# Gates, raw context and weights: moving three kinds of loads in a two-layer conditioned transformer kernel

## The chip, the cores and the metric

The kernel runs on one core of a Trainium2 chip. The metric is the device time of one execution, in microseconds (us). The engines are named as the profile names them: PE (TensorE, matrix products), PEld (its weight loads), DVE (VectorE), ACT (ScalarE), POOL (GpSimd) and SP (SyncE, which here only issues DMAs and waits).

## What is computed

The input is 64 sequences of 128 tokens with 256 features (`x`), a context of the same shape (`ctx_1024`) and one conditioning vector for each sequence. Three attention blocks with 16 heads follow each other, and then an MLP. Cut to what matters here:

```python
# block 0: cross-attention, both inputs normalised and modulated
xq, xkv = ada_ln(x, cond), ada_ln(ctx, cond)
x = x + attend(xq @ Wq, xkv @ Wkv) @ Wp
# block 1: self-attention on the modulated, normalised x, with a gate
x = x + g_sa * (attend(qkv of (ln(x) * (1 + sc_sa) + sh_sa)) @ sa_proj_w + b)
# block 2: cross-attention; keys and values come from the RAW context
x = x + attend(ln(x) @ q_w, ctx @ kv_w) @ ca_proj_w + b
# MLP with a gate
x = x + g_ff * (gelu((ln(x) * (1 + sc_ff) + sh_ff) @ fc1_w) @ fc2_w + b)
```

All products are in float32. Softmax is taken over 128 keys, with the row maximum subtracted.

## The kernel before

One task is one sequence `n` (B = 64) in one of three blocks `l`. The order is written out by hand as a pipeline of 207 slots (`SLOTS`): a sequence starts every 3 slots (`STEP`), and a block starts 5 slots after the one before it (`PERIOD`). In every slot each engine runs one piece of each stage, for different sequences: b projects q and k (L810) and v (L818); c computes the scores for the row maximum (L795); d computes them again transposed, with the maximum folded in as a 17th row (L837), and attends (L874); n copies the attention and divides; a projects out (L825), adds the residual and normalises (L861 transposes the result). So three slots make a period that repeats, with these differences:

- **slot 3n+1** (here "the fc1 slot") also runs the MLP's first product (L890),
- **slot 3n+2** ("the fc2 slot") also runs its second product (L900), and in it PE transposes the raw context of the next sequence (L855) into `Y1`, which ACT copies to `crT` (L510),
- **slot 3n** ("the short slot") has no MLP work, and PE transposes the normalised inputs in it (L847).

`crT` has 5 buffers, since a context is transposed at slot 3n-1 and used by block 2 at slot 3n+11. The semaphores `tc_done` and `tc_copied` order this; PE also waits for `tc_copied` in `attend`, because attention uses `Y1` too.

SP issues nearly all DMAs, in program order, and waits before many of them. In each slot these are: the ones row of k (L352), then, when ACT has copied q and k to SBUF (L533), four copies that spread q and k to the layout of the products (`pad_q` L340 and L341, `pad_k` L347 and L348, 480 KB in all), which the scores of the next slot (L795) wait for; then the maximum goes out to DRAM (`store_max`, L359) and, once it has landed, is read back into the 17th row (`pad_max`, L364). Inputs are loaded in the fc1 slot (L319, L320), the result is stored at the end of the fc2 slot (L375). `load_gate` (L370) broadcasts one row of 4 x 256 gate values from DRAM to all 128 partitions (512 KB) at the beginning of the short slot, behind L352 and ahead of `pad_q`. A gate is first read by POOL at slot 3n+5 (L461). POOL issues the moves of the attention sums (L467, L468) and the later weights (L413): block 1's four weights at slot 3, block 2's at slots 6 to 9, and the MLP's in four transfers of 512 KB at slots 10 to 13. PE waits for them at slots 6, 11 and 16.

Of the kernel before, what the change touches and what calls it, by code (L numbers as in the profile page):

```python
# [24 lines left out]
P = 128  # L25
D = 256
# [85 lines left out]
def build(nc, a, out):  # L112
    with ExitStack() as ctx:
# [41 lines left out]
        c_in = ring(2, "c_in", [P, D])  # L155
        crT = ring(5, "crT", [P, KT, P])
        xb = ring(6, "xb", [P, D])
# [67 lines left out]
        t0_done = sem("t0_done")  # L225
        tc_done = sem("tc_done")
        t0_copied = sem("t0_copied")
        tc_copied = sem("tc_copied")
        o_gated = sem("o_gated")
# [7 lines left out]

        xc_loaded = sems("xc_loaded", 2)
        gate_loaded = sems("gate_loaded", 5)
        y_stored = sems("y_stored", 2)  # L240
# [50 lines left out]
        N_W0 = 16 * 4  # L291
        N_W = 16 * 4

        (EXP_COND, COND_PLUS_1, COND_INVERTED, SILU_READY, SILU_TRANSPOSED, SILU_COPIED) = range(1, 7)
# [16 lines left out]
        def _(sp):  # L311
# [49 lines left out]
            def pad_max(slot, n, l):  # L361
# [3 lines left out]
                             max_dram[slot % 2].rearrange("(c g) q -> g c q", g=G)[:, 0:C4]).then_inc(m_padded[l], 16)  # L365

            def load_gate(n):
                after(sp, y_gated, n - 4)
                after(sp, xb_ready[2], n - 4)
                sp.dma_start(gate[n % 5][:, :, :].rearrange("p r d -> p (r d)"),  # L370
                             gates_dram[n:n + 1, :].to_broadcast([P, 4 * D])).then_inc(gate_loaded[n % 5], 16)
# [5 lines left out]
            for slot in range(SLOTS):  # L377
                if task_b(slot - 1):
                    pad_ones(*task_b(slot - 1))
                if slot == 3:  # L380
                    store_gates()
                if single(3, slot) is not None:
                    load_gate(single(3, slot))
                n = single(1, slot)
                if n is not None and n + 2 < B:
                    sp.wait_ge(tc_done, n + 1)
                    sp.wait_ge(in_h_ready, n + 1)
                    sp.wait_ge(xb0_ready, n + 1)
                    load_inputs(n + 2)
                if task_b(slot):  # L390
                    pad_q(slot, *task_b(slot))
                    pad_k(slot, *task_b(slot))
                if task_c(slot):
                    store_max(slot, *task_c(slot))
                    pad_max(slot, *task_c(slot))
                if task_fc2(slot) is not None:
                    store(task_fc2(slot))
# [4 lines left out]
        def _(pool):  # L402
# [12 lines left out]
            def load_weights(slot):  # L415

                fc1, fc2 = a["L1_xcond_fc1_w"], a["L1_xcond_fc2_w"]
                if slot == 0:
                    load_weight(w_o[0][:, :, :], weight_loads[3][1], wo0_loaded)
                if slot == 3:  # L420
                    pool.wait_ge(m_padded[0], 16)
                    for tile, ap in weight_loads[4:8]:
                        load_weight(tile[:, :, :], ap, w1_loaded)
                if 6 <= slot < 10:
                    tile, ap = weight_loads[slot + 2]
                    load_weight(tile[:, :, :], ap, w2_loaded)
                if 10 <= slot < 12:
                    t = slot - 10
                    load_weight(w_fc1[:, t:t + 1, :], fc1[t * P:(t + 1) * P, :], wfc_loaded)
                if 12 <= slot < 14:  # L430
                    t = 4 * (slot - 12)
                    load_weight(w_fc2[:, t:t + 4, :], fc2[t * P:(t + 4) * P, :], wfc_loaded)

# [50 lines left out]
        def _(act):  # L484
# [21 lines left out]

            def context_copy(n):
                act.wait_ge(tc_done, n + 1)
                after(act, v_done[2], n - 4)
                nc.scalar.copy(flat(crT[n % 5][:, :, :]), Y1[:, 0:D]).then_inc(tc_copied, 1)  # L510

            def transposed_copy(slot, n, l):
# [49 lines left out]

            context_copy(0)
            for slot in range(SLOTS):
                if task_n(slot):
                    attention_copy(slot - 1, *task_n(slot))
                if task_b(slot):
                    kq_copy(slot, *task_b(slot))
                if task_i(slot + 1) is not None:
                    context_copy(task_i(slot + 1))  # L570
                if task_d(slot):
                    exps(slot, *task_d(slot))
                if task_i(slot) is not None:
                    inputs_copy(slot, task_i(slot))
                if task_fc1(slot) is not None:
                    gelu(task_fc1(slot), 0)
                    gelu(task_fc1(slot), 1)
                if task_a(slot) and task_a(slot)[1] != 1:
                    transposed_copy(slot, *task_a(slot))
# [153 lines left out]
        def _(pe):  # L733
# [64 lines left out]
            def project_kq(slot, n, l):  # L798
# [5 lines left out]
                if l == 2:  # L804
                    pe.wait_ge(tc_copied, n + 1)
                y0_free(slot)
                for c0, w, tile in ((0, w_q[l], src), (D, w_k[l], (cT, src, crT[n % 5])[l])):
                    for m in range(KT):
# [5 lines left out]
            def project_v(slot, n, l):  # L814
                y2_free(slot)
                src = (cT, xT[(slot - 1) % 2], crT[n % 5])[l]
                for t in range(KT):
                    last_op = nc.tensor.matmul(Y2[:, 0:D], src[:, t, :], w_v[l][:, t, :], start=t == 0, stop=t == KT - 1)  # L818
                last_op.then_inc(v_done[l], 1)
# [30 lines left out]

            def transpose_context(slot, n):
                pe.wait_ge(xc_loaded[n % 2], 32 * (n // 2 + 1))
                after_task(pe, att_copied, last(task_d, slot - 1))
                for t in range(KT):
                    last_op = nc.tensor.transpose(Y1[:, t * P:(t + 1) * P], c_in[n % 2][:, t * P:(t + 1) * P], ident)  # L855
                last_op.then_inc(tc_done, 1)

            def transpose_x(slot, n, l):
# [5 lines left out]
            def attend(slot, n, l):  # L864
                pe.wait_ge(v_copied[l], n + 1)
                after_task(pe, att_copied, last(task_d, slot - 1))
                if last(task_i, slot + 1) is not None:
                    pe.wait_ge(tc_copied, last(task_i, slot + 1) + 1)
                for e, done in ((0, exp_a_done), (1, exp_b_done)):
# [33 lines left out]

            transpose_context(-1, 0)
            for slot in range(SLOTS):
# [13 lines left out]
                if slot == 16:  # L919
                    pe.wait_ge(wfc_loaded, N_W)  # L920
                if task_c(slot):
# [6 lines left out]
                if task_a(slot):  # L928
                    project_out(slot, *task_a(slot))
                if task_i(slot + 1) is not None:  # L930
                    transpose_context(slot, task_i(slot + 1))
                if task_b(slot) and slot % STEP != 0:
# [61 lines left out]
```

## Time and profile before

| what | value |
|---|---|
| median of 3 runs | 1972.71 us (1967.52 to 1978.34) |
| the profiled execution | 1969.15 us |
| its span (first to last instruction) | 1967.3 us |
| PE busy | 1869.7 us, 95% |
| DVE, ACT, POOL busy | 1470.7, 1291.1, 578.2 us |
| granted PE clock, mean | 0.978 of full speed |

The three runs differ by 10.8 us, 0.5%. The span is the profiled execution less 1.85 us around it. Busy shares are means over the whole span; the first 150 us fill the pipeline and the last 120 us drain it, and in both PE is busy less and its granted clock falls at times.

### The profile page before, as it was taken

The numbers are of one execution on the slowest core, as the hardware profiler recorded it, in microseconds if no ns is written. First come the engines' busy times: TensorE is split into PE (matmuls) and PEld (weight loads), VectorE is DVE, ScalarE is ACT, GpSimd is POOL, SyncE is SP. The second block draws the span as 40 slices with busy tenths as digits, with TensorE's granted clock in tenths as the row PEclk, the third lists the DMA queues.
The fourth block names the chain that finished last, engine by engine and source line by source line (L and its number), as shares of the span: only waits on it lengthen the run. The fifth ranks groups of instructions, "written<-read, shape, count | busy, mean of one in ns | idle before, by whom it ended". The sixth has DMA issues, their size and how long they took to land.

```text
span 1967.3 us, 61472 instructions
## 1 busy us (share of the span) xinstructions
PE 1869.7 (95%) x23882; PEld 1600.4 (81%) x23882; DVE 1470.7 (75%) x2584; ACT 1291.1 (66%) x2751; POOL 578.2 (29%) x986
## 2 busy tenths in 40 slices
PE   5789999999999999999999999999999999999986
PEld 5578888888888888888888888888888888888865
DVE  3567877777777777787787787778878887877642
ACT  2357766766766766767776776667677766766642
POOL 2222333223323232232233333233332333332210
PEclk9789999999999999999999999999999999999978
DMA  5343333333333333333333333333333333333210
GB/s 184 106 135 95 106 115 97 93 109 95 95 109 98 97 105 98 96 109 100 93 108 113 100 98 107 101 97 107 113 101 93 106 110 99 104 107 95 71 37 25
DMA packets 188127, 198.04 MB, mean 101 GB/s; under 512 B 49921, under 2 KB 170689, under 8 KB 187713
## 3 DMA queue, kind: packets, MB, share of 16 engines
q1 hardware_dynamic: 174256, 164.46, 27.6%
q0 software_dynamic: 13584, 29.65, 4.3%
q8 instruction: 194, 3.18, 0.7%
q14 instruction: 93, 0.75, 0.1%
HBM read 61.10 MB, written 11.80 MB: 37 GB/s over the span
## 4 chain that ended last, share of the span: by engine, by line
PE 89%; DMA 4%; issue 2%; DVE 2%; ACT 1%; SPq 1%; POOL 0%; ACTq 0%; DVEq 0%; POOLq 0%
PE ps_y L810 20%; PE ps_y L890 13%; PE ps_y L900 12%; PE ps_x L837 10%; PE ps_y L874 9%; PE ps_y L825 8%; PE ps_y L818 7%; PE ps_x L795 6%; DMA qp<-q 3%; PE ps_y L861 2%; PE ps_y L847 1%; DVE nm L646 1%; PE ps_y L855 1%; SPq L340 0%; ACT q L533 0%
## 5 line engine op out<-in xcount | busy, mean ns | idle before, releaser
L646 DVE TENSOR_REDUCE nm<-ps_x 128x16 f32<-128x2048 f32 x192 | 439.9, 2291 | 119.2 <-PE ps_x L795 119.0
L541 ACT ACTIVATE prob<-ps_x 128x1024 f32<-128x1024 f32 x384 | 372.4, 1022 | 200.6 <-PE ps_x L837 200.6
L638 DVE RECIPROCAL rsum<-o_sum 128x256 f32<-128x256 f32 x192 | 334.9, 1744 | 19.0 <-DMA o_sum<-att 19.0
L467 POOL DMA_DIRECT2D o_sum<-att x192 | 110.7, 576 | 717.7 <-ACT o_sum L551 703.9
L533 ACT ACTIVATE q<-ps_y,cols 128x128 f32<-128x128 f32 x384 | 120.0, 364 | 251.3 <-PE ps_y L810 251.3
L890 PE MATMUL ps_y<-mlpT,w_fc 128*128 128x128 f32 x2048 | 266.0, 285 | 0.9 <-ACT mlpT L490 0.9
L890 PEld LDWEIGHTS ps_y<-mlpT,w_fc 128*128 128x128 f32 x2048 | 248.5, 198 | 9.3 <-ACT mlpT L490 1.3
L900 PE MATMUL ps_y<-w_fc,hT 128*128 128x256 f32 x1024 | 248.0, 386 | 1.9 <-ACT hT L559 1.5
L837 PEld LDWEIGHTS ps_x<-qp,kp 17*128 17x128 f32 x6144 | 193.0, 189 | 69.6 <-issue 69.5
L837 PE MATMUL ps_x<-qp,kp 17*128 17x128 f32 x6144 | 229.9, 287 | 5.6 <-DVE nm L646 2.6
L810 PE MATMUL ps_y<-xT,w_q 128*128 128x128 f32 x1536 | 227.4, 292 | 4.0 <-ACT cT L490 2.9
L452 POOL TENSOR_TENSOR rstd<-ve,eps_pow 128x1 f32<-128x1 f32 x192 | 107.5, 560 | 411.0 <-DVE ve L677 411.0
L874 PE MATMUL ps_y<-prob,v 128*32 128x128 f32 x6144 | 209.6, 277 | 1.1 <-ACT prob L541 1.0
L900 PEld LDWEIGHTS ps_y<-w_fc,hT 128*128 128x128 f32 x1024 | 184.6, 190 | 30.1 <-ACT hT L559 1.9
L810 PEld LDWEIGHTS ps_y<-xT,w_q 128*128 128x128 f32 x1536 | 190.7, 195 | 19.4 <-issue 5.5
L825 PE MATMUL ps_y<-w_o,oT 128*128 128x256 f32 x768 | 202.3, 387 | 3.9 <-DVE oT L641 3.9
L550 ACT COPY att<-ps_y 128x512 f32<-128x512 f32 x192 | 117.9, 614 | 122.2 <-PE ps_y L874 122.2
L874 PEld LDWEIGHTS ps_y<-prob,v 128*32 128x32 f32 x6144 | 156.4, 110 | 42.4 <-issue 33.2
L683 DVE TENSOR_SCALAR hn<-xres,mv,rstd 128x256 f32<-128x256 f32 x192 | 79.4, 413 | 133.7 <-POOL rstd L452 133.7
L795 PEld LDWEIGHTS ps_x<-kp,qp 16*128 16x128 f32 x3072 | 104.2, 187 | 88.4 <-issue 68.0
L795 PE MATMUL ps_x<-kp,qp 16*128 16x128 f32 x3072 | 129.4, 284 | 47.2 <-issue 20.5
L559 ACT ACTIVATE hT<-ps_y,cols 128x128 f32<-128x128 f32 x512 | 139.5, 381 | 12.3 <-PE ps_y L890 11.6
(89 smaller groups left out, 2807.0 us busy)
## 6 DMA issues: line engine op xcount, KB each, us to landing
gate<-gates_scratch SPq DMA_DIRECT2D x64, 512.0 KB, 3.9
qp<-q SPq DMA_DIRECT2D x192, 128.0 KB, 2.2
kp<-k SPq DMA_DIRECT2D x192, 128.0 KB, 2.2
o_sum<-att POOLq DMA_DIRECT2D x384, 64.0 KB, 2.2
qp<-q SPq DMA_DIRECT2D x192, 112.0 KB, 2.3
kp<-k SPq DMA_DIRECT2D x192, 112.0 KB, 2.3
x_in<-in_x SPq DMA_DIRECT2D x64, 128.0 KB, 2.1
c_in<-in_ctx SPq DMA_DIRECT2D x64, 128.0 KB, 2.4
```

What stands on the lines that cost most here:

```text
L541: nc.scalar.activation(prob[:, :, 2 * e:2 * e + 2, :], x_of[:, :, 2 * e:2 * e + 2, :], ACT.Exp, scale=SCALE).then_inc(done[l], 1)
L559: last_op = nc.scalar.activation(hT[:, m, :], src[:, j * P:(j + 1) * P], ACT.Gelu_apprx_tanh, bias=cols[:, FC1B + m:FC1B + m + 1])
L638: nc.vector.reciprocal(flat(rsum[:, :, :]), o_and_sum[:, 1, :]).then_inc(sum_inverted[l], 1)
L646: nc.vector.tensor_reduce(nm[slot % 2][:, 0:H].rearrange("p (c g) -> p g c", g=G), x_of, AX.X, ALU.max, negate=True).then_inc(max_done[l], 1)
L795: last_op = nc.tensor.matmul(x_of[:, g, c, :], qp[l][r, c, :], kp[l][r, c, :], start=True, stop=True)
L810: last_op = nc.tensor.matmul(Y0[:, c0 + m * P:c0 + (m + 1) * P], w[:, t, m * P:(m + 1) * P], tile[:, t, :], start=t == 0, stop=t == KT - 1)
L818: last_op = nc.tensor.matmul(Y2[:, 0:D], src[:, t, :], w_v[l][:, t, :], start=t == 0, stop=t == KT - 1)
L825: last_op = nc.tensor.matmul(Y3[:, 0:D], oT[(slot - 1) % 2][:, t, :], w_o[l][:, t, :], start=t == 0, stop=t == KT - 1)
L837: last_op = nc.tensor.matmul(x_of[:, g, c, :], kp[l][r, c, :].bitcast(F32), qp[l][r, c, :].bitcast(F32), start=True, stop=True)
L874: last_op = nc.tensor.matmul(Y1[32 * g:32 * g + 32, c0:c0 + P], flat(v[l][:, 8 * t + 2 * g + e, :, :]), prob[:, g, 2 * e + t, :], start=Tr ...
L890: last_op = nc.tensor.matmul(dst[:, j * P:(j + 1) * P], w_fc1[:, t, m * P:(m + 1) * P], mlpT[:, t, :], start=t == 0, stop=t == KT - 1)
L900: last_op = nc.tensor.matmul(Y0[:, 0:D], hT[:, m, :], w_fc2[:, m, :], start=m == 0, stop=m == MT - 1)
```

## The change

Four edits. (1) The raw context is given a second time as a DRAM input `ctx_T`, transposed by layout on the host; SP loads it (L370 of the new file, 128 KB, rows of 512 bytes) at slot 3n+8 straight into `crT`, which then needs 2 buffers. The transposes on PE (L855), the copies on ACT (L510) and their semaphores go. (2) `load_gate` moves from the beginning of slot 3n+3 to slot 3n+4, behind that slot's `pad_max`. (3) Block 1's weights come in two pairs, at slots 0 and 2; the first MLP weight and half of block 2's come at slot 3, the other half at slots 5 and 6. (4) The second MLP weight comes in four quarters at slots 8 to 11.

```diff
-        crT = ring(5, "crT", [P, KT, P])
+        crT = ring(2, "crT", [P, KT, P])
...
+            def load_context(n):
+
+                after(sp, v_done[2], n - 1)
+                sp.dma_start(crT[n % 2][:, :, :], a["ctx_T"][n].rearrange("(t p) q -> p t q", p=P)).then_inc(crT_loaded[n % 2], 16)
+
...
-                if single(3, slot) is not None:
-                    load_gate(single(3, slot))
+                if single(8, slot) is not None:
+                    load_context(single(8, slot))
                 n = single(1, slot)
                 if n is not None and n + 2 < B:
-                    sp.wait_ge(tc_done, n + 1)
                     sp.wait_ge(in_h_ready, n + 1)
                     sp.wait_ge(xb0_ready, n + 1)
                     load_inputs(n + 2)
...
                     pad_max(slot, *task_c(slot))
+                if single(4, slot) is not None:
+                    load_gate(single(4, slot))
                 if task_fc2(slot) is not None:
...
                 if slot == 0:
                     load_weight(w_o[0][:, :, :], weight_loads[3][1], wo0_loaded)
+                    for tile, ap in weight_loads[4:6]:
+                        load_weight(tile[:, :, :], ap, w1_loaded)
+                if slot == 2:
+                    pool.wait_ge(s_done[0], 1)
+                    for tile, ap in weight_loads[6:8]:
+                        load_weight(tile[:, :, :], ap, w1_loaded)
                 if slot == 3:
                     pool.wait_ge(m_padded[0], 16)
-                    for tile, ap in weight_loads[4:8]:
-                        load_weight(tile[:, :, :], ap, w1_loaded)
-                if 6 <= slot < 10:
-                    tile, ap = weight_loads[slot + 2]
+                    for t in range(KT):
+                        load_weight(w_fc1[:, t:t + 1, :], fc1[t * P:(t + 1) * P, :], wfc_loaded)
+                    for tile, ap in weight_loads[8:10]:
+                        load_weight(tile[:, :, :], ap, w2_loaded)
+                if slot in (5, 6):
+                    tile, ap = weight_loads[slot + 5]
                     load_weight(tile[:, :, :], ap, w2_loaded)
-                if 10 <= slot < 12:
-                    t = slot - 10
-                    load_weight(w_fc1[:, t:t + 1, :], fc1[t * P:(t + 1) * P, :], wfc_loaded)
-                if 12 <= slot < 14:
-                    t = 4 * (slot - 12)
-                    load_weight(w_fc2[:, t:t + 4, :], fc2[t * P:(t + 4) * P, :], wfc_loaded)
+                if slot in (8, 9, 10, 11):
+                    t = 2 * (slot - 8)
+                    load_weight(w_fc2[:, t:t + 2, :], fc2[t * P:(t + 2) * P, :], wfc_loaded)
...
-            def context_copy(n):
-                act.wait_ge(tc_done, n + 1)
-                after(act, v_done[2], n - 4)
-                nc.scalar.copy(flat(crT[n % 5][:, :, :]), Y1[:, 0:D]).then_inc(tc_copied, 1)
...
                 if l == 2:
-                    pe.wait_ge(tc_copied, n + 1)
+                    pe.wait_ge(crT_loaded[n % 2], 16 * (n // 2 + 1))
...
-            def transpose_context(slot, n):
-                pe.wait_ge(xc_loaded[n % 2], 32 * (n // 2 + 1))
-                after_task(pe, att_copied, last(task_d, slot - 1))
-                for t in range(KT):
-                    last_op = nc.tensor.transpose(Y1[:, t * P:(t + 1) * P], c_in[n % 2][:, t * P:(t + 1) * P], ident)
-                last_op.then_inc(tc_done, 1)
...
             def attend(slot, n, l):
                 pe.wait_ge(v_copied[l], n + 1)
                 after_task(pe, att_copied, last(task_d, slot - 1))
-                if last(task_i, slot + 1) is not None:
-                    pe.wait_ge(tc_copied, last(task_i, slot + 1) + 1)
...
+    give("ctx_T", np.asarray(inputs["ctx_1024"]).transpose(0, 2, 1))
```

SP's order from the fc1 slot's read-back to the end of the fc2 slot, in the repeating part, before (the last row is the first copy of the short slot; `qp`, `kp` are the spread q and k, `max_scratch` the maximum in DRAM, the names in brackets the semaphores waited for):

```order
L364 DMA qp_1<-max_scratch0 4x4x128 [waits q_padded1,m_stored1]
L352 DMA kp_0<-ones_row 4x512 [waits k_padded0]
L340 DMA qp_2<-q32_1 128x256 [waits st_done2,q_copied2]
L341 DMA qp_2<-q32_1 112x256
L347 DMA kp_2<-k32_1 128x256 [waits st_done2,k_copied2]
L348 DMA kp_2<-k32_1 112x256
L359 DMA max_scratch1<-nmT_1 4x32x32 [waits m_padded2,mt_ready0]
L364 DMA qp_0<-max_scratch1 4x4x128 [waits q_padded0,m_stored0]
L375 DMA out_x<-y_0 128x256 [waits y_ready]
L352 DMA kp_2<-ones_row 4x512 [waits k_padded2]
L370 DMA gate_4<-gates_scratch 128x1024 [waits xb_ready2,y_gated]
L340 DMA qp_1<-q32_0 128x256 [waits st_done1,q_copied1]
```

The same stretch of SP's order now, from behind the fc1 slot's read-back (here `load_gate` is L375, `load_context` L370 and the store L380):

```order
L375 DMA gate_3<-gates_scratch 128x1024 [waits xb_ready2,y_gated]
L352 DMA kp_0<-ones_row 4x512 [waits k_padded0]
L370 DMA crT_1<-in_ctx_T 128x2x128 [waits v_done2]
L340 DMA qp_2<-q32_1 128x256 [waits st_done2,q_copied2]
L341 DMA qp_2<-q32_1 112x256
L347 DMA kp_2<-k32_1 128x256 [waits st_done2,k_copied2]
L348 DMA kp_2<-k32_1 112x256
L359 DMA max_scratch1<-nmT_1 4x32x32 [waits m_padded2,mt_ready0]
L364 DMA qp_0<-max_scratch1 4x4x128 [waits q_padded0,m_stored0]
L380 DMA out_x<-y_0 128x256 [waits y_ready]
L352 DMA kp_2<-ones_row 4x512 [waits k_padded2]
L340 DMA qp_1<-q32_0 128x256 [waits st_done1,q_copied1]
```

The gate has left the place ahead of the short slot's q and k, and stands with the new context load some five issues ahead of the fc2 slot's.

PE's order in the fc2 slot, before:

```order
L810 MATMUL ps_y0<-crT_2,w_k_2 128x128 x4
L825 MATMUL ps_y3<-w_o_0,oT_0 128x256 [waits t_copied1,o_ready0]
L825 MATMUL ps_y3<-w_o_0,oT_0 128x256
L855 MATMUL ps_y1<-consts,c_in_0 128x128 [waits att_copied2,xc_loaded0]
L855 MATMUL ps_y1<-consts,c_in_0 128x128
L818 MATMUL ps_y2<-w_v_2,crT_2 128x256 [waits gelu_done]
```

and now:

```order
L813 MATMUL ps_y0<-crT_0,w_k_2 128x128 x4
L828 MATMUL ps_y3<-w_o_0,oT_0 128x256 [waits t_copied1,o_ready0]
L828 MATMUL ps_y3<-w_o_0,oT_0 128x256
L821 MATMUL ps_y2<-w_v_2,crT_0 128x256 [waits gelu_done]
L821 MATMUL ps_y2<-w_v_2,crT_0 128x256
```

Two transposes are gone, and nothing has taken their place. Written out in full, with loads, products and the instructions that only wait, PE's program has 49,623 instructions before and 49,114 now; one period has 773 of them before (744 loads and products, 29 waits) and 765 now (740 and 25).

POOL's order at slots 10 to 12, before:

```order
L413 DMA w_fc1<-in_L1_xcond_fc1_w 128x1024
L452 TENSOR_TENSOR rstd_1<-ve_1,eps_pow 128x1
L461 TENSOR_TENSOR xb_2<-xres_1,gate_2 128x256
L413 DMA w_fc1<-in_L1_xcond_fc1_w 128x1024
L467 DMA o_sum_1<-att_1 64x256
L468 DMA o_sum_1<-att_1 64x256
L445 TENSOR_TENSOR xb_4<-x_in_0,rows 128x256
L413 DMA w_fc2<-in_L1_xcond_fc2_w 128x4x256
```

and now:

```order
L419 DMA w_fc2<-in_L1_xcond_fc2_w 128x2x256
L463 TENSOR_TENSOR rstd_1<-ve_1,eps_pow 128x1
L472 TENSOR_TENSOR xb_2<-xres_1,gate_2 128x256
L419 DMA w_fc2<-in_L1_xcond_fc2_w 128x2x256
L478 DMA o_sum_1<-att_1 64x256
L479 DMA o_sum_1<-att_1 64x256
L456 TENSOR_TENSOR xb_4<-x_in_0,rows 128x256
```

Three transfers of 512 KB have become two of 256 KB here.

## Rows read from the trace of the kernel before

**Rows 1.** The page: PE's busy time, the chain by engine, the DMA queues.

```profile
PE 1869.7 (95%) x23882; PEld 1600.4 (81%) x23882; DVE 1470.7 (75%) x2584; ACT 1291.1 (66%) x2751; POOL 578.2 (29%) x986
...
q8 instruction: 194, 3.18, 0.7%
...
PE 89%; DMA 4%; issue 2%; DVE 2%; ACT 1%; SPq 1%; POOL 0%; ACTq 0%; DVEq 0%; POOLq 0%
```

**Rows 2.** The chain in order of time (start, us, what), fc2 slot to short slot.

```profile
918.64 0.22 PE ps_y L855 x2
...
932.08 1.01 PE ps_y L874 x32
933.09 0.09 issue
```

**Rows 3.** Timeline of SP: start and duration of the gate's issue, once in a period.

```profile
167.66 0.39 SPq L370 DMA_DIRECT2D gate<-gates_scratch  x1
...
310.43 0.38 SPq L370 DMA_DIRECT2D gate<-gates_scratch  x1
...
840.65 0.38 SPq L370 DMA_DIRECT2D gate<-gates_scratch  x1
...
1469.11 0.38 SPq L370 DMA_DIRECT2D gate<-gates_scratch  x1
...
1725.74 0.38 SPq L370 DMA_DIRECT2D gate<-gates_scratch  x1
...
1841.68 0.38 SPq L370 DMA_DIRECT2D gate<-gates_scratch  x1
```

**Rows 4.** Timeline of SP, the short slot of a long period, from the gate on.

```profile
428.50 0.38 SPq L370 DMA_DIRECT2D gate<-gates_scratch  x1
...
432.02 1.88 SPq L347 DMA_DIRECT2D kp<-k  x1
433.95 0.59 SPq L348 DMA_DIRECT2D kp<-k  x1
```

**Rows 5.** Timeline of SP, an fc2 slot; then one clean period from its fc1 slot on.

```profile
421.51 1.69 SPq L347 DMA_DIRECT2D kp<-k  x1
...
912.81 0.57 SPq L364 DMA_DIRECT2D qp<-max_scratch  x1
...
920.31 0.59 SPq L348 DMA_DIRECT2D kp<-k  x1
...
926.72 0.38 SPq L370 DMA_DIRECT2D gate<-gates_scratch  x1
928.98 0.52 SPq L340 DMA_DIRECT2D qp<-q  x1
...
930.24 0.55 SPq L347 DMA_DIRECT2D kp<-k  x1
930.84 0.60 SPq L348 DMA_DIRECT2D kp<-k  x1
```

**Rows 6.** Timeline of PE: scores after a short slot, then after an fc2 slot.

```profile
436.32 0.67 PE L795 MATMUL ps_x<-kp,qp 16*128 16x128 f32 x16 [1.45 <-issue]
...
925.64 0.67 PE L795 MATMUL ps_x<-kp,qp 16*128 16x128 f32 x16
```

**Rows 7.** DMAs of the clean short slot, 928 to 933.2 us: KB, us to landing.

```profile
kp<-k SPq DMA_DIRECT2D x1, 112.0 KB, 2.3
```

**Rows 8.** The page's DMA issues: count, KB each, median us to landing.

```profile
gate<-gates_scratch SPq DMA_DIRECT2D x64, 512.0 KB, 3.9
...
c_in<-in_ctx SPq DMA_DIRECT2D x64, 128.0 KB, 2.4
```

**Rows 9.** Timeline of PE while the pipeline fills, with idle time in brackets.

```profile
48.00 1.12 PE L795 MATMUL ps_x<-kp,qp 16*128 16x128 f32 x16 [5.85 <-DMA qp<-q]
...
116.92 0.67 PE L795 MATMUL ps_x<-kp,qp 16*128 16x128 f32 x16 [2.54 <-DMA qp<-q]
117.53 2.08 PE L810 MATMUL ps_y<-xT,w_q 128*128 128x128 f32 x8
...
127.22 1.16 PE L810 MATMUL ps_y<-xT,w_q 128*128 128x128 f32 x8
```

More of the change, by code:

```diff
@@ L225, in build @@
         t0_done = sem("t0_done")
-        tc_done = sem("tc_done")
         t0_copied = sem("t0_copied")
-        tc_copied = sem("tc_copied")
         o_gated = sem("o_gated")
@@ L238, in build @@
         xc_loaded = sems("xc_loaded", 2)
+        crT_loaded = sems("crT_loaded", 2)
         gate_loaded = sems("gate_loaded", 5)
@@ L292, in build @@
         N_W = 16 * 4
+        N_WFC = 16 * (KT + 4)
         (EXP_COND, COND_PLUS_1, COND_INVERTED, SILU_READY, SILU_TRANSPOSED, SILU_COPIED) = range(1, 7)
@@ L561, in gelu @@
                 last_op.then_inc((gelu_a_done, gelu_done)[half], 1)
-            context_copy(0)
             for slot in range(SLOTS):
@@ L568, in _ @@
                     kq_copy(slot, *task_b(slot))
-                if task_i(slot + 1) is not None:
-                    context_copy(task_i(slot + 1))
                 if task_d(slot):
@@ L804, in project_kq @@
                 if l == 2:
-                    pe.wait_ge(tc_copied, n + 1)
+                    pe.wait_ge(crT_loaded[n % 2], 16 * (n // 2 + 1))
                 y0_free(slot)
-                for c0, w, tile in ((0, w_q[l], src), (D, w_k[l], (cT, src, crT[n % 5])[l])):
+                for c0, w, tile in ((0, w_q[l], src), (D, w_k[l], (cT, src, crT[n % 2])[l])):
                     for m in range(KT):
@@ L815, in project_v @@
                 y2_free(slot)
-                src = (cT, xT[(slot - 1) % 2], crT[n % 5])[l]
+                src = (cT, xT[(slot - 1) % 2], crT[n % 2])[l]
                 for t in range(KT):
@@ L902, in fc2 @@
                     last_op.then_inc(fc2_done, 1)
-            transpose_context(-1, 0)
             for slot in range(SLOTS):
@@ L919, in _ @@
                 if slot == 16:
-                    pe.wait_ge(wfc_loaded, N_W)
+                    pe.wait_ge(wfc_loaded, N_WFC)
                 if task_c(slot):
@@ L929, in _ @@
                     project_out(slot, *task_a(slot))
-                if task_i(slot + 1) is not None:
-                    transpose_context(slot, task_i(slot + 1))
                 if task_b(slot) and slot % STEP != 0:
```

## The prediction, made before the changed kernel ran

> **What bounds the kernel now.** I read the page first: PE is busy 95% of the span and makes up 89% of the chain that ended last, so a PE instruction taken away counts in full unless something else is about to end last [rows 1]. Then the chain in order of time over one period: it is PE from end to end, with one short gap before the scores that follow the short slot [rows 2]. That gap of 0.09 us is the place to watch. The short slot has no MLP work, and in it SP's four copies of q and k, issued in one burst, must land before the next scores: the last copy is issued at 930.84 and lands 2.3 us later, at 933.14 [rows 5, 7]; PE ends its attention at 932.08 + 1.01 = 933.09 [rows 2]. PE bounds the period, but in the short slot the q and k path is level with it to 0.1 us and has no slack. Behind the fc2 slot it has: the last copy at 920.31 would be there by 922.6, and the scores begin at 925.64 [rows 5, 6].
>
> Third, the gate's issue, which comes once a period and so is a clock of the loop [rows 3]. Between 167.66 and 1841.68 us there are 58 periods: 1674.0 / 58 = 28.86 us each. Between 1469.11 and 1725.74 there are 9: 28.51 each. Between 310.43 and 840.65 there are 18: 29.46 each. So a period is either clean (28.5) or long, long ones come in stretches, and over the steady part they cost 1674.0 - 58 x 28.51 = 20.4 us: 18 x 0.95 = 17.0 in the first stretch, 115.94 - 4 x 28.51 = 1.9 in the last four periods, 1.5 elsewhere.
>
> Fourth, a long period in detail: SP's third copy takes 1.88 us to issue in place of 0.55 [rows 4, 5], the fourth goes out 5.45 us after the gate and not 4.12, and PE stands idle for 1.45 us before the next scores [rows 6].
>
> **What makes a period long.** The change supposes that the gate's 512 KB, issued 2.3 us ahead of q, is in the way. In the clean period the gate goes out just as far ahead (926.72, q at 928.98), and k still lands in 2.3 us [rows 5, 7]. And the same copy is held for 1.69 us in an fc2 slot at 421.51, with no gate near [rows 5]; that costs nothing there, thanks to the slack. So I look for something that drifts against the loop. The queue named "instruction" moved 194 packets and 3.18 MB [rows 1], 16.4 KB each; PE's program has 49,623 instructions, 256 for each packet. I take these packets to be PE's instruction fetches, one each time PE passes 256 instructions, and SP's issue to be held when one falls into its burst. A period has 773 PE instructions, 3 x 256 + 5, so the three fetches move 5 instructions earlier in each period and come round again after 51. The long stretches begin at 310 and at 1726 us, 49 periods apart [rows 3]: that is the support for this reading, and it is a reading, not a row. In numbers: let p be the place of the period's first fc1 product in PE's program, modulo 256. The 18 long periods are those with p from 179 over 255 to 8.
>
> **The change part by part.**
>
> *The transposes on PE.* Two in each fc2 slot, 0.22 us on the chain [rows 2]. There are 64 pairs; 59 lie on the chain, and the first few wait beside other things while the pipeline fills. 59 x 0.22 = 13.0 us saved. In a long period it is saved too, since it lies in another slot than the stall. ACT's 64 copies are off the path: nothing. The new wait, PE on the context at slot 3n+11, has its load issued three slots (28 us) ahead: nothing.
>
> *The context's DMA.* 64 loads of 128 KB on SP's queue, one issue of about half a microsecond each, at the beginning of the fc2 slot. The nearest row is the plain context, 128 KB, landing in 2.4 us [rows 8]. What stands behind it are that slot's q and k, which have 3 us of slack: nothing. At worst the slack is used up and 0.2 us a period reach PE (12 us).
>
> *The gate.* In the short slot one issue of 0.38 us goes, at a time when SP waits for q anyway: nothing. At the new place it is issued behind the fc1 slot's read-back, so near 913.4 in the clean period shown, and lands 3.9 us later, at 917.3 [rows 5, 8], ahead of the fc2 slot's four copies, the last of which goes out at 920.31. The ones row and the context stand behind it in SP's queue; the ones row is read more than a slot later. POOL reads the gate in the fc2 slot, behind that slot's normalisation, and the residual that needs POOL's sum comes five slots later. So the move costs nothing; what it gains is the question.
>
> A rule of the Trainium skill speaks for the gain: the page "DMA: Bandwidth & Descriptors", section "Queues, rings and completion order", says that on each DMA engine the descriptors of one issuer are consumed in ring order, so q and k would queue behind the gate. By that rule every period should suffer, and the move would take out all of the 20.4 us. The rows say otherwise: a clean period lands k in 2.3 us behind a gate [rows 5, 7] and has only 0.09 us to gain [rows 2].
>
> *The long periods after the change.* A period now has 765 PE instructions, 3 x 256 - 3. The fetches therefore move 3 instructions later each period, and the cycle is 85 periods. Counting through the changed program, p starts at 113, falls to 2, goes on from 255 and ends at 195: it lies in the bad range from the 36th to the 59th period, 24 in all. If a hit costs what it costs now, 24 x 0.95 = 22.8 us; with some 2 us elsewhere, 24.8 against 20.4 now: 4.4 us lost. Bounds: zero, if hits cost nothing without the gate (20.4 gained); and 24 x 1.45, the whole idle time of [rows 6], = 34.8 (14.4 lost). I take the middle, since the hold at 421.51 without a gate was about as long as the one with it.
>
> *The weights while the pipeline fills.* PE idles 5.85 us before 48.00, where gate and inputs stand right ahead of q and k; without the gate I expect about 1 us less. Before 116.92 it idles 2.54 us, with 512 KB loads of POOL in flight, and then runs at the low clock: eight products in 2.08 us against 1.16 at 127.22 [rows 9]. Now those loads are 256 KB, none is issued at slot 12, and no gate goes ahead of q: about 1.5 us back in idle time, and 1.6 in clock if it stays up. Against it, slots 2 and 3 get more: 512 KB beside the maximum's first round trip, and 1.5 MB where there was 1 MB, perhaps 1 us. Net 3 us saved; bounds 7 saved and 3 lost.
>
> **The sum.** Against the profiled execution: 1969.15 - 13.0 - 3.0 + 4.4 = 1957.6 us. The median of the runs is 3.6 us above that execution, and runs scatter by 0.5%; I put 1960.
>
> **The rivals.**
> *A, the gate was the cause.* Then all long periods go: 1969.15 - 13 - 3 - 20.4 = 1933 us, and half of it gives 1943. For it: the stalled burst follows the gate in all 18 long periods of the first stretch. Against it: it does so in all clean ones too, and a hold occurs without a gate.
> *B, the time hides elsewhere.* If the q and k path or another engine ends last once PE is shorter, the 13 us don't come, and the loss of 4.4 stays: 1969 - 3 + 4 = 1970. Against it: the chain, and the fc2 slot's slack. The change would then do what it says and show nothing.
> *C, slower.* The bad range of p may be wider than where I saw it, since SP's bursts and the new loads shift. Price: up to 1.45 us for each further period, in the short slot [rows 6]. It ends above +0.5% once long periods cost 13 + 3 + 20.4 + 9.9 = 46 us, that is 32 of them at 1.45; all 58 would give 1969.15 - 16 - 20.4 + 84 = 2017 us.
>
> **Chances.** Forecast 0.55, within 1950 to 1969; A in whole or in part 0.25; B 0.13; C 0.07. A measurement of this kernel tells about 0.5% (9.9 us) from no change, so the line for "faster" is 1962.8. Nearly all of A and some three quarters of the forecast lie below it: faster 0.65. Same 0.28, from the rest of both and from B; slower 0.07. For 8 in 10 the range takes in A's half-way case and B: 1936 to 1971.
>
> **What would show it.** PE's L855 and ACT's L510 gone, PE busy about 14 us less. A clean period of 28.29 us instead of 28.51. No long periods at 300 to 850 us; long ones from about 1130 us to the end of the steady part. If A is right, there are none at all; if they sit where they sat, my reading of the fetches is wrong. A wait of PE for `crT`, or of POOL for the gate, would make the "nothing" terms wrong.

## The result and the profile after

| what | before | after |
|---|---|---|
| median of 4 runs | 1973.12 us (1967.52 to 1978.34) | 1950.74 us (1948.80 to 1953.35) |
| the profiled execution | 1969.15 us | 1953.35 us |
| its span | 1967.3 us | 1951.5 us |

The ratio of the times is 0.9883, 95% interval [0.9855, 0.9912]: 22.4 us by the medians. The profiled execution of before was its second fastest and that of after its slowest, so the two profiles show only 15.8 us of it.

The page of after, the lines that answer to [rows 1] and [rows 8] (busy time and count of each engine; the queue of the instruction fetches; the chain; the gate's issues):

```profile
PE 1862.3 (95%) x23754; PEld 1594.5 (82%) x23754; DVE 1470.6 (75%) x2584; ACT 1270.8 (65%) x2687; POOL 579.6 (30%) x988
...
q8 instruction: 192, 3.15, 0.7%
...
PE 91%; issue 2%; DVE 2%; DMA 2%; ACT 1%; SPq 0%; POOL 0%; ACTq 0%; DVEq 0%; POOLq 0%
...
gate<-gates_scratch SPq DMA_DIRECT2D x64, 512.0 KB, 4.0
```

128 products are gone, and PE is still what bounds the kernel. The chain in order of time shows the fc2 slot without its two transposes, and the short slot with the same small gap as in [rows 2]:

```profile
912.13 1.01 PE ps_y L868 x32
913.14 0.07 issue
...
926.29 0.87 PE ps_y L828 x4
927.16 0.86 PE ps_y L821 x4
928.02 1.10 PE ps_x L840 x32
```

The most telling view is the busy time by stretch (width, busy time of PE, PEld, DVE, ACT and POOL with instruction counts, granted clock, share of the DMA engines, GB/s). Before:

```profile
300.00:850.00 550.00, 530.35 (x6946) 454.71 (x6945) 428.43 (x745) 376.56 (x802) 165.49 (x280) 1.00 0.33 100
1300.00:1800.00 500.00, 495.44 (x6502) 425.07 (x6501) 399.31 (x704) 353.19 (x752) 155.59 (x264) 1.00 0.34 103
```

After:

```profile
300.00:850.00 550.00, 545.74 (x7158) 468.39 (x7157) 442.49 (x775) 383.80 (x810) 171.17 (x290) 1.00 0.35 108
1300.00:1800.00 500.00, 484.39 (x6366) 415.75 (x6364) 394.18 (x686) 340.29 (x721) 152.44 (x259) 1.00 0.35 105
```

PE's idle time is width less busy. Between 300 and 850 us it fell from 19.7 to 4.3 us; between 1300 and 1800 us it rose from 4.6 to 15.6. The long periods did not go; they moved to the other end of the run. They look as they did in [rows 4] and [rows 6]. SP's timeline of after around the fc2 slot and the short slot of one of them, and PE's scores behind it:

```profile
1523.65 0.39 SPq L375 DMA_DIRECT2D gate<-gates_scratch  x1
...
1529.20 1.90 SPq L347 DMA_DIRECT2D kp<-k  x1
...
1539.50 1.53 SPq L347 DMA_DIRECT2D kp<-k  x1
```

```profile
1534.90 0.67 PE L798 MATMUL ps_x<-kp,qp 16*128 16x128 f32 x16
1543.40 0.67 PE L798 MATMUL ps_x<-kp,qp 16*128 16x128 f32 x16 [1.06 <-issue]
```

The gate was issued at 1523.65, two slots earlier, and landed in about 4 us. It was done 10 us before the short slot's burst, and the third copy of that burst is still held for 1.53 us. The same hold in the fc2 slot (1529.20) costs PE nothing.

To take the span apart I use the start of PE's transposes of the inputs, one group in each period. After:

```profile
143.91 0.66 PE L850 MATMUL ps_y<-consts,in_hn 128*128 128x128 f32 x4
...
1307.04 0.66 PE L850 MATMUL ps_y<-consts,in_hn 128*128 128x128 f32 x4
...
1801.20 0.66 PE L850 MATMUL ps_y<-consts,in_hn 128*128 128x128 f32 x4
```

Before:

```profile
142.70 0.66 PE L847 MATMUL ps_y<-consts,in_hn 128*128 128x128 f32 x4
...
1816.78 0.66 PE L847 MATMUL ps_y<-consts,in_hn 128*128 128x128 f32 x4
```

That is 58 periods: 1674.1 us before, 1657.3 now. The commonest period is 28.46 before and 28.24 now, so:

| part of the span | before | after | difference |
|---|---|---|---|
| fill of the pipeline | 142.7 | 143.9 | +1.2 |
| 58 clean periods | 1650.7 | 1637.9 | -12.8 |
| what long periods add | 23.4 | 19.4 | -4.0 |
| drain | 150.5 | 150.3 | -0.2 |

### The profile page after: what moved, and what is told of

Its sections match the earlier page's. It is cut to its first block, busy times and chain, and to the rows that moved or that the text cites. A ratio compares the mean times of both kernels' runs of the same rounds, so it can differ in the third digit from the quotient of the medians.

```text
span 1951.5 us, 60904 instructions
## 1 busy us (share of the span) xinstructions
PE 1862.3 (95%) x23754; PEld 1594.5 (82%) x23754; DVE 1470.6 (75%) x2584; ACT 1270.8 (65%) x2687; POOL 579.6 (30%) x988
## 4 chain that ended last, share of the span: by engine, by line
PE 91%; issue 2%; DVE 2%; DMA 2%; ACT 1%; SPq 0%; POOL 0%; ACTq 0%; DVEq 0%; POOLq 0%
PE ps_y L813 20%; PE ps_y L884 13%; PE ps_y L894 12%; PE ps_x L840 10%; PE ps_y L868 9%; PE ps_y L828 8%; PE ps_y L821 8%; PE ps_x L798 6%; PE ps_y L857 3%; DMA qp<-q 2%; PE ps_y L850 2%; DVE nm L649 1%; PE ps_x L748 0%; DVE rsum L641 0%; SPq L340 0%
## 5 line engine op out<-in xcount | busy, mean ns | idle before, releaser
L641 DVE RECIPROCAL rsum<-o_sum 128x256 f32<-128x256 f32 x192 | 334.7, 1743 | 15.8 <-DMA o_sum<-att 15.7
L565 ACT ACTIVATE hT<-ps_y,cols 128x128 f32<-128x128 f32 x512 | 139.5, 381 | 12.8 <-PE ps_y L884 12.0
```

The source lines that it names most:

```text
L565: last_op = nc.scalar.activation(hT[:, m, :], src[:, j * P:(j + 1) * P], ACT.Gelu_apprx_tanh, bias=cols[:, FC1B + m:FC1B + m + 1])
L641: nc.vector.reciprocal(flat(rsum[:, :, :]), o_and_sum[:, 1, :]).then_inc(sum_inverted[l], 1)
```

## The experiments

All compare with the kernel before, whose median in these sets of runs was 1972.3 to 1973.3 us. Below, the clean period of a kernel is its commonest one, and the "excess" is its 58 periods less 58 times the clean one, in its profiled execution; a period is long from 0.3 us above the clean one.

### Do the fetches make a period long? Four kernels that park them

A wait on a semaphore that has long been reached holds nothing up, but counts as an instruction of PE (two waits written one after the other make one: the 114 of the shifted kernel below added 57 to its PE program). Six such waits in each fc1 slot make a period of 768 = 3 x 256 PE instructions, so the fetches no longer drift. The number of waits at the start sets where they stand: with 2 + 2 + 2, away from all bursts of SP's copies; with 64 + 64 + 64, inside them. Edit to the changed kernel (the number N is 2 or 64):

```diff
+            for _ in range(N):
+                pe.wait_ge(cond_loaded, N_COND)
...
+                for _ in range({5: N, 8: N}.get(slot, 0)):
+                    pe.wait_ge(cond_loaded, N_COND)
+                if task_fc1(slot) is not None:
+                    for _ in range(6):
+                        pe.wait_ge(cond_loaded, N_COND)
```

Parked outside the bursts:

> The changed kernel with 3 more PE instructions in each period (768 = 3 x 256; they are waits that are long satisfied) and 3 more ahead of slot 9, so that the period's first fc1 product stands at 119 modulo 256 in every period. Fetch theory (SP's burst in the short slot is held when PE passes a multiple of 256 instructions in it): no long period at all, 28.24 us each plus at most 0.1 for the waits; the 19.4 us that long periods cost in the profile of after go: 1953.4 - 19.4 = 1934 us, up to 1940 with the waits. Rival (long periods come from the traffic itself, at times of their own): as many long periods as after, 1948 to 1955 us.

Parked inside them:

> The same 3 waits in each period, but 96 more PE instructions ahead of slot 9 in place of 3, in stretches in which PE idles; the fc1 product stands at 212 modulo 256 in every period. Fetch theory: every period is long, by 0.83 us (the mean of the 17 long ones in a row of after) to 1.0 us: 58 x 0.9 = 52 us over the run parked at 119, so about 1986 us, up to 5 more for the waits at the beginning. Rival: within 5 us of the run parked at 119.

Both again with the gate's load at its old place, ahead of the short slot's copies:

```diff
+                if single(3, slot) is not None:
+                    load_gate(single(3, slot))
                 if single(8, slot) is not None:
                     load_context(single(8, slot))
...
-                if single(4, slot) is not None:
-                    load_gate(single(4, slot))
```

> As the run parked at 119, but with the gate load back at its old place, at the beginning of the short slot ahead of q and k. Fetch theory: the gate alone costs nothing, within 3 us of the run parked at 119 (periods of 28.24 to 28.3 us). Gate theory (its 512 KB ahead of q and k hold them up): 0.95 us in each of 58 periods, 55 us more.

> Parked at 212, with the gate load at its old place. Fetch theory: every period long; if the gate makes a hit dearer, it shows here: before, a long period cost 1.0 us, after 0.83, so up to 0.2 x 58 = 12 us above the run parked at 212 with the new place. Gate theory: as the run parked at 119 with the old place.

| kernel | median | ratio to before | excess | long periods |
|---|---|---|---|---|
| parked outside | 1945.60 | 0.9868 [0.9844, 0.9892] | 3.8 | 4 |
| parked inside | 2029.11 | 1.0300 [1.0269, 1.0330] | 84.6 | 58 |
| outside, gate at old place | 1950.42 | 0.9893 [0.9872, 0.9914] | 6.6 | 6 |
| inside, gate at old place | 2051.29 | 1.0404 [1.0367, 1.0441] | 100.0 | 57 |

The clean period of these four is put at 28.47 us, the commonest of the kernel parked outside; the two parked inside have none of their own. The fetches' place decides, as expected, and both rivals are out: parked inside is not within 5 us of parked outside, and the gate's old place does not cost 55 us. But all four sizes were missed. The waits in the periods cost more than the 0.1 us that I allowed for each period (1945.6 us in place of 1934 to 1940), a long period costs 1.46 us in the kernel parked inside, not 0.9 (2029.1 us in place of about 1986), and the gate's old place costs 4.8 and 22.2 us, not up to 3 and 12.

Two kernels with the same work, loads and gate differ by 83.5 us for the place at which the fetches stand. Parked inside, the kernel is slower than the one before. SP's timeline of that kernel, one short slot; then PE's:

```profile
169.05 0.52 SPq L340 DMA_DIRECT2D qp<-q  x1
169.62 0.60 SPq L341 DMA_DIRECT2D qp<-q  x1
170.32 1.72 SPq L347 DMA_DIRECT2D kp<-k  x1
172.08 0.60 SPq L348 DMA_DIRECT2D kp<-k  x1
```

```profile
174.67 0.67 PE L800 MATMUL ps_x<-kp,qp 16*128 16x128 f32 x16 [1.51 <-DMA kp<-k]
175.27 1.77 PE L815 MATMUL ps_y<-xT,w_q 128*128 128x128 f32 x8
176.84 1.91 PE L815 MATMUL ps_y<-cT,w_k 128*128 128x128 f32 x8
```

The third copy is held for 1.72 us, and PE idles 1.51. Behind that the eight products take 1.77 and 1.91 us; at the full clock eight took 1.16 [rows 9]. So a hit sometimes costs twice: the wait, then a few microseconds at the lower clock. The view of the DMA queues, from 168.5 to 173 us of this kernel, has one packet of PE's program in the burst, and the copy lands in 3.3 us:

```profile
q8 instruction: 1, 0.02, 2.2%
...
kp<-k SPq DMA_DIRECT2D x1, 128.0 KB, 3.3
```

The same view of the kernel parked outside, over a short slot's burst (936.3 to 938.9 us), has no line of queue 8, and the copy lands in 2.1 us:

```profile
q1 hardware_dynamic: 288, 0.26, 33.7%
q0 software_dynamic: 22, 0.02, 2.9%
q14 instruction: 1, 0.01, 1.1%
...
kp<-k SPq DMA_DIRECT2D x1, 128.0 KB, 2.1
```

I then put the start of every packet of queue 8 beside every burst of four copies whose first issue lies between 150 and 1790 us. A burst counts as held when its four issues take over 2.8 us together (2.26 is usual). What separates the bursts is how far behind their first issue a fetch starts: no held burst has it nearer than 0.5 us or farther than 2.5. The two right columns ask the same of the short slot's burst alone, in each of the 58 periods, and count the long periods.

| kernel | fetch 0.5 to 2.5 us behind: held / bursts | otherwise: held / bursts | short slot, fetch so: long / periods | short slot, otherwise: long / periods |
|---|---|---|---|---|
| before | 34 / 50 | 0 / 120 | 19 / 19 | 4 / 39 |
| after | 71 / 91 | 0 / 82 | 22 / 22 | 3 / 36 |
| parked outside | none | 0 / 172 | none | 4 / 58 |
| parked inside | 95 / 145 | 0 / 19 | 58 / 58 | none |
| all twelve kernels of this text | 581 / 811 | 0 / 1232 | 245 / 247 | 41 / 449 |

With the fetch 1 to 2 us behind, 352 of 398 bursts are held. The kernel parked outside has its fetches 3.6 us and more behind the first issue, when the four are through. So in these twelve traces there is no hold without a fetch at that distance, and with one in the short slot nearly every period is long; the parked kernels show that moving the one moves the other. In the kernel before, such periods hold 19.6 of the 23.4 us of excess, and in after 18.0 of 19.4. The long periods without such a fetch have no held burst in the short slot; the four of the kernel parked outside begin within 6 us of long ones of the shifted kernel below (at 424, 709, 1308 and 1338 us; there at 425, 709, 1303 and 1332). What makes them stays open, and so does the mechanism by which the fetch holds up SP.

### Moving the fetches without parking them

The same waits at the start only, 38 + 38 + 38 of them, and none in the periods: the drift stays 3 instructions a period, but starts 57 later, which moves the late stretch behind the end of the run.

```diff
+            for _ in range(38):
+                pe.wait_ge(cond_loaded, N_COND)
...
+                for _ in range({5: 38, 8: 38}.get(slot, 0)):
+                    pe.wait_ge(cond_loaded, N_COND)
```

> The changed kernel with 57 PE instructions (waits that are long satisfied) ahead of slot 9 and none in the periods, so that p, the place of the period's first fc1 product modulo 256, runs from 170 down to 252 and stays out of the bad range nearly to the end. Fetch theory: the stretch of long periods from 1307 us on is gone, clean periods of 28.24 us, and with the three waits a period saved the run is below the one parked at 119: 1935 to 1941 us. Rival (the late stretch belongs to the time in the run or to the traffic): the stretch stays, 1950 us or more.

Measured: 1935.37 us (1931.15 to 1938.25), ratio 0.9808 [0.9787, 0.9830]: faster than both kernels, 15.4 us below the changed one by the medians. The late stretch has gone, PE's idle time in it is 4.8 us, not 15.6:

```profile
1300.00:1800.00 500.00, 495.22 (x6530) 425.16 (x6528) 401.01 (x702) 350.65 (x744) 156.15 (x264) 1.00 0.35 107
```

6 periods are long, the excess is 5. It came in as expected (1935 to 1941 us). It is 10.2 us below the kernel parked outside, and its clean period is the shorter one, 28.24 us against 28.47: 13 us in 58 periods. That is the price of the waits and not of the place of the fetches: the shifted kernel too has periods with the fetch 3.7 to 4.3 us behind the short slot's burst, as nearly all parked ones are, and most of them take 28.23 or 28.24 us.

### What each part of the change is worth

The transposes alone (gate and weights' loads as before):

> One edit alone: the raw context by DMA in place of the transposes; the gate at its old place, the weights as before. PE's instructions in a period are 765 as in after, so the long periods move late as in after. Theory: 12.8 us from the transposes; hits cost 0.2 to 0.7 us more each than in after, so 1955 to 1963 us. Rival (the gate's move made the gain): 1968 us or more.

The change with only the gate's load put back (the diff is the one above):

> The changed kernel with only the gate put back at the beginning of the short slot. Theory: the gate makes a hit dearer (parked at 212 it was 22 us in 58 periods, some 0.4 us a hit) and a clean period dearer by 0.05 us: 23 hits x 0.4 + 3 = 12 us above after, 1958 to 1965 us. If the gate did nothing: 1951.

The change with only the weights' loads put back:

> The changed kernel with only the weights' loads put back to their old slots. Prediction on record: 3 us dearer than after (bounds 7 dearer, 3 cheaper). Since PE's position in its program at slots 5 to 13 is the same as in after, fetches hit the same bursts and the difference is the weights' alone: 1949 to 1957 us, with the fill up to the short slot at slot 15 ending at 141 to 148 us where after has 143.9.

The kernel before, with only the gate's load moved:

```diff
-                if single(3, slot) is not None:
-                    load_gate(single(3, slot))
...
+                if single(4, slot) is not None:
+                    load_gate(single(4, slot))
```

> The kernel before with its gate alone moved behind the read-back of the slot after; PE's program and so the place of the fetches are those of before. Theory (gate makes each hit dearer by about 0.5 us, nothing otherwise): before had 23 long periods, 23 x 0.5 = 12 us less, 1958 to 1963, with the long periods in the same places (300 to 850 us) at 0.5 us each, not 1.0. Rival (gate is no part of it): 1973, long periods as before. Rival (gate alone is the cause of the long periods): none left, 1950 or less.

The shifted kernel with the gate's load put back:

> The shifted kernel with the gate issued at its old place, ahead of the short slot's q and k. Theory (the gate costs nothing in a clean period and about half a microsecond more in each period in which an instruction fetch falls into SP's burst): the shifted kernel had 6 long periods, so 6 x 0.5 = 3 us are added, and a few tenths of a microsecond in the fill: 1936 to 1942. Rival (the gate in the way of q and k costs the same 14 us wherever the fetches fall, as between the changed kernel and the one with its gate put back): 1949 to 1950. If the later place of the gate is also what the fill gains from, up to 4 us more.

| kernel | median (range) | ratio to before | clean period | excess | fill |
|---|---|---|---|---|---|
| transposes only | 1962.95 (1961.01 to 1964.75) | 0.9950 [0.9932, 0.9968] | 28.24 | 29.9 | 143.4 |
| gate put back | 1964.92 (1956.04 to 1965.44) | 0.9954 [0.9935, 0.9973] | 28.24 | 36.1 | 139.1 |
| weights put back | 1953.86 (1944.97 to 1960.16) | 0.9889 [0.9857, 0.9921] | 28.24 | 25.6 | 146.9 |
| gate only | 1966.49 (1961.69 to 1971.26) | 0.9966 [0.9941, 0.9990] | 28.46 | 23.5 | 141.8 |
| shifted, gate put back | 1941.30 (1938.38 to 1944.25) | 0.9842 [0.9802, 0.9882] | 28.24 | 7.8 | 139.9 |

All but the gate only came in within what I had expected of them.

**The transposes.** They alone give 10.4 us by the medians. In the profiled pair they give 5.6: 0.22 us in each of 58 periods, 12.8 us, less 6.5 that long periods add with the new drift (29.9 against 23.4), less 0.7 in the fill.

**The gate.** Six pairs of kernels differ in its place alone. The later place is faster in all of them: by 6.8 us (before), 5.9 (shifted), 4.8 (parked outside), 9.1 (weights as before), 14.2 (the change), 22.2 (parked inside). My expectation for the gate alone, 1958 to 1963 with hits of half the size, was missed (a hit: a period whose short slot's burst a fetch meets as above). Here is the view by stretch of that kernel, gate moved and all else as before:

```profile
300.00:850.00 550.00, 531.08 (x6939) 455.55 (x6939) 427.66 (x745) 376.61 (x800) 165.35 (x280) 1.00 0.32 99
```

The long periods sit where they sat, and PE idles 18.9 us in this stretch against 19.7. A hit costs 1.01 us in the mean with the gate moved (22 of them) and 1.03 before (19). So the gate is not what made them long.

It is not free in the other periods either. The mean of the periods that are not long is higher with the gate ahead of q and k in all five pairs that have such periods: 28.52 against 28.48 (before), 28.29 against 28.24 (the change), 28.27 against 28.25 (weights as before), 28.29 against 28.25 (shifted), 28.54 against 28.50 (parked outside). That is 0.03 to 0.05 us a period, 2 to 3 us over 58, which the commonest period does not show. It is a part of the 5 to 7 us of the three smallest gains; the rest lies in fill, drain and the spread of the runs, which one profile each does not separate.

The largest gap among the kernels that are not parked is the changed kernel with the gate put back:

```profile
1300.00:1800.00 500.00, 479.75 (x6194) 413.31 (x6195) 382.66 (x667) 332.70 (x705) 148.13 (x251) 0.98 0.34 103
```

The granted clock is 0.98 in this stretch, where after has 1.00. Six of the long periods there take 31.0 to 31.7 us. One of them on PE's timeline, and SP's issues before it:

```profile
1488.41 0.67 PE L798 MATMUL ps_x<-kp,qp 16*128 16x128 f32 x16 [1.62 <-DMA qp<-q]
1489.01 1.28 PE L813 MATMUL ps_y<-xT,w_q 128*128 128x128 f32 x8
1490.09 1.92 PE L813 MATMUL ps_y<-cT,w_k 128*128 128x128 f32 x8
```

```profile
1480.42 0.38 SPq L375 DMA_DIRECT2D gate<-gates_scratch  x1
...
1483.94 2.09 SPq L347 DMA_DIRECT2D kp<-k  x1
```

The idle time before the scores is longer than in after (1.62 against 1.06 us), and then PE runs at the lower clock for a few microseconds: eight products take 1.92 us, where eight take 1.16 at the full one [rows 9]. This period is 31.42 us long, 3.2 more than a clean one; a hit in before and after costs 0.8 to 1.0 in the mean. But the gate ahead is neither needed nor enough for it. Periods above 30.5 us are there in 6 cases with the gate put back, 3 with the transposes alone and 22 parked inside with the old place, but also in 17 parked inside with the new place, 2 with the weights put back and 1 with the gate only; before, after, the two shifted kernels and the two parked outside have none. The one of the kernel with the gate only, whose gate is moved:

```profile
405.07 0.67 PE L795 MATMUL ps_x<-kp,qp 16*128 16x128 f32 x16 [1.24 <-DMA qp<-q]
405.67 2.02 PE L810 MATMUL ps_y<-xT,w_q 128*128 128x128 f32 x8
```

The six periods hold 18.1 of the 36.1 us of excess that this kernel has in place of 19.4, so six drops of the clock make up most of the step. That the gate brought them about is argued from one profile each, and from the medians, which are lower with the gate moved in all six pairs; it is not shown.

**The weights' loads.** With them as before the change takes 3.1 us longer by the medians, and the fill is 3.0 us longer in the profiles. Yet with the gate put back the new loads do not help (1964.92 against 1962.95 with the transposes alone). The fills of these kernels lie between 139 and 147 us, that of the changed kernel with the gate put back being 4.9 us shorter than that of after, and the intervals overlap. 3 us is a fair reading of one pair; it is not established.

## Why the prediction was right, and where it was not

It forecast 1960 us within 1936 to 1971, and the median is 1950.74: on the right side and inside the range, 9 us below the forecast. There is luck in the number: for the profiled execution I had summed up 1957.6 and 1953.35 came, but the term of the long periods was off by 8.4 us one way and that of the fill by 4.2 the other.

- **PE bounds the period; each transpose counts in full: right.** 13.0 us were forecast, 12.8 came (28.46 to 28.24 us in 58 periods). The forecast that PE would be busy 14 us less was wrong: 1869.7 to 1862.3 is 7.4 less. Between 0 and 150 us it was busy longer, and its granted clock in the three thirds of that time was 0.86, 0.74 and 0.85 against 0.92, 0.77 and 0.89.
- **Periods are clean or long, and the fetches make them long: right.** The first stretch went and a late one came, also without any gate near. I said 24 long periods, from about 1130 us to the end of the steady part. 17 stand in a row from 1307 us to its end, with 8 before it, the first at 426 us. A fetch meets the short slot's burst in 22 periods, near the 24 that I counted, but not in the same ones: four of them lie between 653 and 853 us, where I had forecast none, and those that begin at 1136, 1222, 1251 and 1279 us, which I had counted in, are clean. The cut by p was only a rough measure of the distance between fetch and burst.
- **The cost of the long periods: the step that failed.** The term "long periods after the change", 24 x 0.95 + 2 = 24.8 against 20.4, a loss of 4.4 us, was mis-sized. The profile shows 19.4 against 23.4, a gain of 4.0. Of the 8.4 us between them, 3.0 are my reading of before: I took 28.51 us, a mean of nine periods, for a clean one, and the commonest is 28.46. Another 4.8 are the hits, 22 at 0.82 us (18.0) in place of 24 at 0.95 (22.8), and 0.6 the rest. I had taken the middle "since the hold at 421.51 without a gate was about as long as the one with it". The hold is as long, yet a hit costs 1.03 us before and 0.82 in after. The gate's place is not the reason: moved alone, it left 1.01. The clock isn't either: no period of these two kernels is above 30.5 us, and the mean granted clock of both long stretches is 1.00. Why a hit costs less in after stays open.
- **The gate: between my forecast and rival A.** It costs little in a period that is not long, 0.03 to 0.05 us, and was not the cause of the long ones. But putting it back costs 14.2 us by the medians, where I had put nothing into the sum. Rival A, all long periods gone, is refuted by the gate alone: 1966.49 us with its long periods in place. By the rule of the Trainium skill that I weighed, page "DMA: Bandwidth & Descriptors", section "Queues, rings and completion order", every period should have suffered. The periods that are not long do suffer, but by those 0.03 to 0.05 us, 2 to 3 us in all, where by that rule I had put the whole 20.4. So the traces agree with the rule in sign at most, and not as the price of the long periods.
- **The weights while the pipeline fills: not shown.** 3 us were to be saved, and the profiles show 1.2 more. The idle times I named did shrink, from 5.85 to 4.13 us and from 2.54 to 1.07 [rows 9], but the clock did not stay up, and the time went elsewhere in the fill. PE's timeline of after:

```profile
49.31 0.67 PE L798 MATMUL ps_x<-kp,qp 16*128 16x128 f32 x16 [4.13 <-issue]
...
117.75 0.67 PE L798 MATMUL ps_x<-kp,qp 16*128 16x128 f32 x16 [1.07 <-DMA qp<-q]
118.34 1.75 PE L813 MATMUL ps_y<-xT,w_q 128*128 128x128 f32 x8
```

- **The context's DMA: right, it costs nothing.** It lands in 3.4 us, not the 2.4 of the nearest row; its issue takes 0.43 us, and its slot's scores have no gap. No PE wait on `crT` shows. Its line in the view of after's DMAs:

```profile
crT<-in_ctx_T SPq DMA_DIRECT2D x64, 128.0 KB, 3.4
```

- **Rivals B and C.** B is out: the 12.8 us came. C's mechanism is real, and the kernel parked inside shows its price, 2029 us, with the gate moved and all else of the change in place; my figure for it, 58 hits at 1.45, was 2017. The hits cost 84.6 us there, where I had 84; the kernel parked inside also pays for the waits in its periods. The change as it stands was spared it by the start of its fetches.
- **The median.** 6.6 us of the 22.4 are not in the profiled pair: these two executions are 1969.15 of 1967.52 to 1978.34 and 1953.35 of 1948.80 to 1953.35.

## What to carry to other kernels

In a loop bound by one engine, compare the length of single periods before looking for a cause in one of them: a wait that comes and goes over the run and drifts against the loop is not caused by what stands beside it in every period. Where a kernel's periods come in clean and long stretches, count the bounding engine's instructions per period against its fetches, and try a shift by some waits at the start, not in the loop, where they cost time in every period; here that is worth 15 us on top of the change. And any edit that changes an instruction count moves such stretches, so a gain or loss of half a per cent may be that alone.

## What the hardware showed that I had not expected

- A burst of four DMA issues of SP is held, by 0.6 to 1.8 us, only when one of PE's instruction fetches (one packet of 16.4 KB for each 256 instructions) starts 0.5 to 2.5 us behind its first issue: 581 of 811 such bursts, none of 1232 others. By the place of the fetches alone the same work takes 1945.6 or 2029.1 us.
- An idle time of PE of some 1.2 to 2 us before the scores is sometimes followed by a few microseconds at the lower of the clock's two levels, and sometimes not: 1.24 us was at 405.07 us of the kernel with the gate only, and 1.94 us was not at 1371.71 us of the one with the transposes only, where the next eight products take 1.16 us.
- Three more wait instructions of PE in each period, on a semaphore reached long ago, made a clean period 0.23 us longer. That time shows in the gap before the short slot's scores, 0.34 us in place of the 0.07 of the chain of after shown above. The place of the fetches is not the reason, as the shifted kernel shows; what is stays open. PE's timeline of the kernel parked outside:

```profile
912.32 0.67 PE L800 MATMUL ps_x<-kp,qp 16*128 16x128 f32 x16 [0.34 <-DMA kp<-k]
```
